# Another order of the slots in the attention stage of a decoder layer on one core

**Profile.** The page is one execution under the profiler, slowest core; times in us unless marked ns, Lnnn a source line. Parts: engine busy times, 40 slices in busy tenths (PEclk is TensorE's granted clock), DMA queues, the critical chain, the costliest instruction groups (busy, mean ns, idle before and its releaser), DMA issues.

```text
span 437.6 us, 8506 instructions
## 1 busy us (share of the span) xinstructions
PE 355.7 (81%) x2402; PEld 231.0 (53%) x2415; DVE 280.9 (64%) x834; ACT 175.9 (40%) x498; POOL 192.0 (44%) x377
## 2 busy tenths in 40 slices
PE   2638588878987986987998599887989999999791
PEld 1223356656654764766667455444445555555450
DVE  3424257656877767686876876788566666666422
ACT  1211224433543432334444244434455556555404
POOL 9700014312211366531662344436775666656323
PEclk9999969979988788896989779999999999999896
DMA  4763734575617523130112000102211111110063
GB/s 100 167 184 94 214 90 111 181 225 153 186 66 219 181 81 87 32 103 28 41 52 97 2 18 18 50 13 79 76 54 50 45 44 44 42 45 30 19 199 96
DMA packets 53197, 39.56 MB, mean 90 GB/s; under 512 B 7623, under 2 KB 46632, under 8 KB 53147
## 3 DMA queue, kind: packets, MB, share of 16 engines
q1 hardware_dynamic: 50881, 34.33, 28.1%
q0 software_dynamic: 2272, 4.69, 3.2%
HBM read 26.05 MB, written 12.69 MB: 89 GB/s over the span
## 4 chain that ended last, share of the span: by engine, by line
PE 45%; DVE 23%; issue 8%; DMA 6%; POOL 6%; SPq 5%; ACT 5%; another core or an unknown queue 2%; ACTq 0%; POOLq 0%; DVEq 0%
PE pT L1468 6%; PE pS L1468 6%; PE pM L1479 3%; DVE negmax L921 3%; PE pM L1276 2%; PE pT L1445 2%; PE pT L1300 2%; PE pO L1459 2%; DVE PT L1052 2%; POOL rstd L602 2%; PE pS L1290 2%; PE pO L1313 2%; DMA X<-in_x 2%; PE pS L1469 1%
## 5 line engine op out<-in xcount | busy, mean ns | idle before, releaser
L700 POOL DMA_INDIRECT ys<-sim_rhs,row_dest x39 | 40.7, 1045 | 41.7 <-ACT sim_rhs L855 39.9
L921 DVE TENSOR_REDUCE negmax<-pS 128x4 f32<-128x512 f32 x64 | 43.2, 679 | 19.5 <-PE pS L1290 19.3
L755 ACT ACTIVATE PT<-pT 128x512 f32<-128x512 f32 x64 | 38.1, 595 | 43.9 <-PE pT L1300 43.0
L1290 PE MATMUL pS<-Kdiag,Qst 128*128 128x512 f32 x64 | 42.8, 678 | 13.4 <-DMA Qst<-parts_scr 12.9
L1468 PE MATMUL pT<-W,XH 128*128 (+1 forms) x94 | 51.1, 625 | 0.2 <-issue 0.2
L1468 PE MATMUL pS<-W,XH 128*128 (+1 forms) x94 | 49.0, 603 | 0.0
L1052 DVE TENSOR_TENSOR PT<-pT,PT 128x512 f32<-128x512 f32 x47 | 32.4, 690 | 24.6 <-PE pT L1469 11.4
L600 POOL TENSOR_SCALAR vareps<-meanvar 128x1 f32<-128x1 f32 x32 | 7.3, 227 | 88.9 <-DVE meanvar L950 88.7
L839 ACT COPY XH<-pO 128x384 f32<-128x384 f32 x47 | 22.5, 479 | 48.1 <-PE pO L1461 42.2
L1479 PEld LDWEIGHTS pM<-W,XH 128*128 128x128 f32 x188 | 28.0, 191 | 21.2 <-issue 17.5
L622 POOL DMA_INDIRECT xs<-X,slot x32 | 33.5, 1045 | 8.3 <-issue 6.0
(11 more groups left out here) (264 smaller groups left out, 834.0 us busy)
## 6 DMA issues: line engine op xcount, KB each, us to landing
parts_scr<-qk_hi SPq DMA_DIRECT2D x16, 256.0 KB, 2.9
W<-in_L_ffn_w SPq DMA_DIRECT2D x16, 256.0 KB, 3.2
Kdiag<-parts_scr SPq DMA_DIRECT2D x64, 48.0 KB
Qst<-parts_scr SPq DMA_DIRECT2D x32, 96.0 KB
Kst<-parts_scr SPq DMA_DIRECT2D x32, 96.0 KB
Qdiag<-parts_scr SPq DMA_DIRECT2D x64, 48.0 KB
sim_add<-xs SPq DMA_DIRECT2D x39, 65.0 KB
parts_scr<-qk_lo SPq DMA_DIRECT2D x8, 256.0 KB, 3.4
```

Of the source, the lines that this page charges most:

```text
L700: pool.indirect_dma_start(ys.ap(), bass.IndirectOffsetOnAxis(ap=row_dest[:, k:k + 1], axis=0), YO[:, i % RING, :], None).then_inc(s_ysc[i ...
L755: act.activation(PT[:, u % 3, :], pT[:, 0, :], ACT.Exp, scale=SCALE).then_inc(p_sb, 1)
L921: dve.tensor_reduce(out=negmax[:, b % 2, HG * j:HG * (j + 1)], in_=pS[:, u % 2, :].rearrange("p (g k) -> p g k", g=HG), axis=AX.X, op=ALU.max,
L1290: pe.matmul(pS[:, u % 2, :], Qst[:, (b // 2) % 2, j, (b % 2) * P:(b % 2 + 1) * P], Kdiag[:, b % 2, j, :, :], start=True, stop=True).then_i ...
```

**Starting point.**

- time, median of three runs: 437.2 us (435.69 to 444.21)
- the profiled execution: 439.32 us, span 437.6 us
- busy over the span: PE 355.7, DVE 280.9, POOL 192.0, ACT 175.9 us
- exponentials of units 0 to 63 (L755) start: from 42.0 to 240.7 us
- PE busy of 20 us, 40 to 60 / 100 to 120 / 160 to 180 / 240 to 260 us: 13.25 / 18.15 / 15.73 / 14.91 us
- DVE busy in the same stretches: 8.39 / 16.22 / 13.19 / 14.77 us
- granted clock of TensorE there: 0.95 / 1.00 / 0.82 / 0.74
- PE busy of 100 us, 300 to 400 us (tiles of the experts): 94.47 us

**Reference program.**

```python
def decoder_layer(x, ctx):                       # x (16,128,128), ctx (16,120,128), float32
    Q, K, V = circulant(x, wq), circulant(x, wk), circulant(x, wv)      # 16 heads of 8
    a = softmax(einsum("bqhd,bkhd->bhqk", Q, K) / sqrt(8))
    x = layernorm(x + circulant(einsum("bhqk,bkhd->bqhd", a, V), wo))
    sim = (x @ w1)[:, :, None] + (ctx @ w2)[:, None, :] + einsum("bid,bjd->bij", x * w3, ctx) + b
    hq = softmax(sim, 2) @ ctx
    hc = softmax(sim.max(2), 1) @ x              # one row for each sequence
    x = layernorm(x + concat([x, hq, x * hq, x * hc]) @ W_qv + b_qv)
    s = softmax(x @ gate_w.T); idx = top_k(s + gate_b, 2)
    def swiglu(h): g, l = min(h[::2], 7), clip(h[1::2], -7, 7); return g * sigmoid(1.702 * g) * (l + 1)
    routed = sum over the 2 experts e of idx: s[e] * (swiglu((x@w1[e]+b1[e]) * (x@w3[e]+b3[e])) @ w2[e] + b2[e])
    shared = swiglu((x@sw1+sb1) * (x@sw3+sb3)) @ sw2 + sb2
    return layernorm(x + routed + shared)
```

**Patch.** The same instructions are issued in another order; the work and the tiles stay. The projections of a group move from slots -4, -3, 0 (counted from 16 slots ahead of the group's first unit) to -4, -2, 2, and step 0 goes to the front of its slot on TensorE and ScalarE; the spills move from -2 and 1 to -1 and 3. Within a slot SyncE's rows of maxima now come first. The Q stacks are issued three slots earlier, the K stacks one. The six bias loads of slot 7 are put in slots 7, 11 and 15, the two columns of biases in 21, and the shared expert's weights in 13. The routing's count moves from step 7 to step 13 for the first two groups, and with it their scatters by six slots. A group of the shared expert takes 20 slots instead of 18, its last step one place later, and VectorE's step of five operations is split over two slots. The last two experts' up weights are issued in slots 67 and 68 instead of 62 and 63, and TensorE waits for them later.

```diff
 LEAD = 7
-GROUP_STEPS = {-4: 0, -3: 1, 0: 2}
+GROUP_STEPS = {-4: 0, -2: 1, 2: 2}
+SPILL_SLOTS = (-1, 3)
 FIRST_SLOT, LAST_SLOT = -G4 * U - 4, 72
...
 X_SLOTS = {-7: 1, 1: 2, 9: 3}
-SHARED_SLOT, SHARED_SLOTS = 25, 18
+BIAS_SLOTS = {7: 0, 11: 1, 15: 2}
+SHARED_SLOT, SHARED_SLOTS, SHARED_DOWN = 25, 20, 9
 PAD_LOAD = 9
...
 SMALL = 10
-COUNT_STEP, ROUTE_STEPS = 7, 10
-HALVE_SLOTS = {14: E, **{36 + e: e for e in range(E)}}
-UP_SLOTS = {**{15 + 4 * e: e for e in range(E - 2)}, 62: E - 2, 63: E - 1}
-DOWN_SLOTS = {13 + 4 * k: (2 * k, 2 * k + 1) for k in range(E // 2)}
+LATE_COUNT, COUNT_STEP = 7, 13
+ROUTE_STEPS = 10
+HALVE_SLOTS = {22: E, **{36 + e: e for e in range(E)}}
+UP_SLOTS = {**{15 + 4 * e: e for e in range(E - 2)}, 67: E - 2, 68: E - 1}
+DOWN_SLOTS = {17 + 4 * k: (2 * k, 2 * k + 1) for k in range(E // 2)}
 ROUTE_SLOT = 25
-SCATTER_SLOT = ROUTE_SLOT + ROUTE_STEPS
 FFN_SLOT = 67
...
+        def count_step(g):
+            return COUNT_STEP if g < NG - 2 else LATE_COUNT
+
+        def scatter_slot(g):
+            return G4 * U * g + ROUTE_SLOT + count_step(g) + 3
+
         def logit_bank(b):
...
             g, i = divmod(n - SHARED_SLOT, SHARED_SLOTS)
-            return (g, i // 2) if 0 <= g < SG and i % 2 == 0 else None
+            if not 0 <= g < SG or i % 2 or i == 16:
+                return None
+            return (g, 8) if i == 2 * SHARED_DOWN else (g, i // 2)
...
             for n in range(FIRST_SLOT, LAST_SLOT + 1):
+                if n >= -3 and n % U == 1 and (n + 3) // U < B:
+                    max_rows((n + 3) // U)
                 for g in range(NG):
-                    if n == G4 * U * (g - 1) - 2:
-                        spill(g, 0)
-                    if n == G4 * U * (g - 1) + 1:
-                        spill(g, 1)
+                    for i, at in enumerate(SPILL_SLOTS):
+                        if n == G4 * U * (g - 1) + at:
+                            spill(g, i)
+                if n % (2 * U) == 3 and 0 <= (n + 13) // (2 * U) < B // 2:
+                    q_stack((n + 13) // (2 * U))
+                if n % U == 2 and 0 <= (n + 10) // U < B:
+                    k_diag((n + 10) // U)
+                if n % (2 * U) == 7 and 0 <= (n + 9) // (2 * U) < B // 2:
+                    k_stack((n + 9) // (2 * U))
+                if n % U == 0 and 0 <= n // U + 1 < B:
+                    q_diag(n // U + 1)
                 if n in X_SLOTS:
                     load_x(X_SLOTS[n])
-                if n >= -3 and n % U == 1 and (n + 3) // U < B:
-                    max_rows((n + 3) // U)
-                if n % U == 2 and 0 <= (n + 10) // U < B:
-                    k_diag((n + 10) // U)
-                if n % (2 * U) == 6 and 0 <= (n + 10) // (2 * U) < B // 2:
-                    q_stack((n + 10) // (2 * U))
-                if n % (2 * U) == 0 and 0 <= n // (2 * U) + 1 < B // 2:
-                    k_stack(n // (2 * U) + 1)
-                if n % U == 0 and 0 <= n // U + 1 < B:
-                    q_diag(n // U + 1)
-                if n == 7:
-                    row = 0
-                    for routed, shared in ((b1, sb1), (b3, sb3), (b2, sb2)):
-                        for src in (routed.rearrange("e (r p) -> (e r) p", p=P), shared.rearrange("(r p) -> r p", p=P)):
-                            sp.dma_start(bias_f[row:row + src.shape[0], :], src).then_inc(s_biasf, 16)
-                            row += src.shape[0]
+                if n in BIAS_SLOTS:
+                    k = BIAS_SLOTS[n]
+                    routed, shared = ((b1, sb1), (b3, sb3), (b2, sb2))[k]
+                    row = sum(BROWS[:k])
+                    for src in (routed.rearrange("e (r p) -> (e r) p", p=P), shared.rearrange("(r p) -> r p", p=P)):
+                        sp.dma_start(bias_f[row:row + src.shape[0], :], src).then_inc(s_biasf, 16)
+                        row += src.shape[0]
+                if n == 21:
                     for to, src in ((b1_col, sb1), (b3_col, sb3)):
                         sp.dma_start(to[:], src.rearrange("(c p l) -> p c l", c=2, l=2)).then_inc(s_bcol, 16)
+                if n == 13:
                     sp.wait_ge(c_pool, 4)
                     sp.dma_start(xs.ap()[DUMMY:DUMMY + P, :], pad_row[:]).then_inc(s_pad, 16)
-                if n == 11:
                     up_weights(E, s_w_shared)
...
                 if n in UP_SLOTS:
-                    if n >= SHARED_SLOT + SHARED_SLOTS * SG:
+                    if UP_SLOTS[n] >= E - 2:
                         sp.wait_ge(f_ps, 9 * SG)
...
                 for g in range(NG - 1):
-                    if 0 <= n - (G4 * U * g + SCATTER_SLOT) < 2 * G4:
-                        scatter(g, n - (G4 * U * g + SCATTER_SLOT))
+                    if 0 <= n - scatter_slot(g) < 2 * G4:
+                        scatter(g, n - scatter_slot(g))
                 if n % U == 0 and 0 <= n // U < B:
...
                 for g in range(SG):
-                    if n == SHARED_SLOT + SHARED_SLOTS * (g + 1) + 4:
+                    if n == SHARED_SLOT + SHARED_SLOTS * g + 2 * SHARED_DOWN + 4:
                         add_shared(g)
...
                     pool.tensor_scalar(W2[:, e * I:(e + 1) * I], W2[:, e * I:(e + 1) * I], 0.5, None, ALU.mult).then_inc(w2_half, 1)
-                if n == 10:
+                if n == 24:
...
                         pool.tensor_copy(bparts[:, part, :], bias_f[:]).then_inc(bias_step, 1)
-            for i in range(LAST_SLOT + 1 - (G4 * U * (NG - 2) + SCATTER_SLOT), 2 * G4):
+            for i in range(LAST_SLOT + 1 - scatter_slot(NG - 2), 2 * G4):
                 scatter(NG - 2, i)
...
             def front(n):
+                if group_step(n) and group_step(n)[1] == 0:
+                    group(*group_step(n))
                 early = [c for c in chain_steps(n) if c[1] in EARLY]
...
                     copy_logits((n - 13) // U)
-                if group_step(n):
+                if group_step(n) and group_step(n)[1]:
                     group(*group_step(n))
...
                                              op1=ALU.mult).then_inc(f_out, 1)
+
+            def shared_hidden(g, i):
+
+                c, step = i // 4, i % 4
+                done = 9 * g + i
+                if i < 8 and step == 3:
                     dve.wait_ge(f_th, 2 * g + c + 1)
...
                     weights(g)
-                elif k == COUNT_STEP:
+                elif k == count_step(g):
                     first_rows(g)
-                elif k == COUNT_STEP + 1:
+                elif k == count_step(g) + 1:
                     choice_rows(g)
...
                     shared_products(*shared_use(n - 1))
+                if shared_use(n - 2):
+                    shared_hidden(*shared_use(n - 2))
                 if n == EARLY_TILES:
...
                     routing(NG - 1, k)
-                    if k == COUNT_STEP + 1:
+                    if k == LATE_COUNT + 1:
                         padding_rows()
...
                 steps = chain_steps(n)
+                if group_step(n) and group_step(n)[1] == 0:
+                    group(*group_step(n))
                 if 0 <= n + LEAD < U * B:
...
                     logits((n - 13) // U)
-                if group_step(n):
+                if group_step(n) and group_step(n)[1]:
                     group(*group_step(n))
...
                 for g in range(NG - 1):
-                    if n == G4 * U * g + ROUTE_SLOT + COUNT_STEP:
+                    if n == G4 * U * g + ROUTE_SLOT + count_step(g):
                         counts(g)
...
                     pe.wait_ge(s_w_up, 16 * 2 * (E - 2))
-                    pe.wait_ge(s_w_last, 16 * 2 * 2)
                     pe.wait_ge(s_w_down, 16 * E)
...
                     counts(NG - 1)
+                if m == NA:
+                    pe.wait_ge(s_w_last, 16 * 2 * 2)
                 if m in (NA, NA + NE):
```

**Estimate beforehand.** TensorE was taken to bound the attention stage, with short waits from slot order; six kinds of wait summed to 19.9 us, half of which, about 10 us, off 437.2 us gave 427.5 us, range 420 to 437 us.

**Outcome.** The kernel now needs 3.2% less time.

| | before | after |
|---|---|---|
| time, median | 436.44 us (434.05 to 444.21, 4 runs) | 421.61 us (420.62 to 423.07, 4 runs) |
| ratio, 95% interval | | 0.9681 (0.9621 to 0.974) |
| span of the profiled execution | 437.6 us | 421.3 us |
| TensorE busy / not busy over the span | 355.7 / 81.9 us | 347.6 / 73.7 us |
| granted clock, mean | 0.925 | 0.96 |

The change makes the kernel 14.8 us faster by the medians, and 13.4 us from the lowest time before to the lowest after.

A forecast was written before the change was run, and what follows sets the result against it.

The forecast's parts named there:

- TensorE's waits set the pace: Attention stage: TensorE is busy for over four fifths; the rest is mostly short waits made by the order of the slots.
- six kinds of them go (19.9 us): TensorE's waits where the diff acts: Q stacks, rows of maxima, shared down product, count (two waits), transposes of x; together 19.9 us.
- Half of the 19.9 us: Not all of the priced waits come back; half was taken, about 10 us off 437.2 us.
- The kinds at the boundaries of the groups: Waits for Q stacks behind a spill and diagonal blocks 6.5 us, rows of maxima 2.5 us, transposes of x 2.1 us.
- the count's wait of 2.0 us behind the K projection: The count waits another 2.0 us behind the K projection; it moves to slots without that projection.
- 3.2 us of the counts: The count shares a bank with the transposed maxima, costing 3.2 us; it moves to slots without them.
- 3.6 us of the long shared step: VectorE's long shared step holds the shared expert's down product up for 3.6 us.
- VectorE then sets the pace in places: After the change VectorE, with little slack, sets the pace in places, so not all 19.9 us come back; no separate size.
- The waits add up: Six kinds of TensorE wait were priced one by one and summed to 19.9 us.
- The split of VectorE's long shared step: Shared expert: with the step split and the last step a place later, most of the 3.6 us wait goes.
- shared steps in the tail: The two last sequences' chain through the tail stays, now with shared steps and scatters inside it; no size given.
- Scatters that leave the slots of the halving: Scatters leave half of the slots with the halving of weights, of which 0.88 us pieces stand on the chain.

**Why the prediction was right in direction and range, and where its steps failed.**

**The main cause.** Most of the gain comes from the moved projections, spills and loads of Q and K: the waits of TensorE at the boundaries of the groups go. With them alone the kernel took 428.25 us against 442.39 us before (ratio 0.9647; the whole change 0.9681, and 0.9673 on a second chip). From the lowest time before to the lowest after they gained 9.2 us, and 9.7 us on another chip with one of the moves left out; the whole change gained 13.4 and 11.3 us. Neither half carries it: SyncE's new queue order alone gave 2.6 us by the medians and 3.2 us by the lowest times, the later projections and spills (with step 0 in front) alone 2.6 and 4.2 us. With the queue order alone the waits at the one bank pM at each group's boundary stay (2.1 us for ScalarE's copy of x, 2.0 us for the count behind the K projection), and 5.2 us of waiting stay at the scores that read the Q stacks. With the later projections alone the boundaries get quicker (units 12 to 18 take 14.8 instead of 19.5 us), but TensorE still waits 6.7 us for the Q stacks; a later spill now stands ahead of them in the old order of the queue, which would explain it but was not varied by itself. Over units 0 to 34 the halves win 4.0 and 5.2 us, both together 10.9 us.

**TensorE's waits set the pace, and six kinds of them go (19.9 us).** This held: of these six 1.2 us are left in the changed kernel, the wait for the rows of maxima, which was 2.5 us; 1.1 us stay at the scores that read the Q stacks, where it was 6.5 us.

**Half of the 19.9 us comes back, 10 us, so 427.5 us.** (The prediction writes 427.5 for 437.2 less 10, which is 427.2.) Measured were 14.8 us and 421.61 us, inside the range of 420 to 437 us near its lower end. The mis-sized term is this half, taken alike from every kind. The kinds at the boundaries of the groups, the Q stacks, the rows of maxima and the transposes of x, were priced at 11.1 us, and the moves that act on them also took the count's wait of 2.0 us behind the K projection; half of these 13.1 us is 6.6 us, and the moves gave 9.2 to 14.1 us. Left are 3.2 us of the counts and 3.6 us of the long shared step; the counts gave nothing on top of the moved loads, and the shared steps alone gave nothing. In the changed kernel these moves and the rest win time between units 32 and 48 (49.96 us, 56.32 us with the loads alone) and lose over half of it behind the last exponential (200.2 us, 196.4 us with the loads alone). At the last exponential the changed kernel was 19.6 us ahead, close to the whole 19.9 us and not half, and the tail gave 3.3 us back.

**VectorE then sets the pace in places.** This held: TensorE's wait for the normalized X1, which VectorE makes, grew from 3.9 to 11.7 us. TensorE's time not busy fell from 81.9 to 73.7 us, 8.2 us, near the 10 us forecast; that agreement is luck, as the next point shows.

**The clock, of which the prediction says nothing.** Half of the 16.3 us between the spans is busy time of TensorE (355.7 to 347.6 us), while the mean granted clock rose from 0.925 to 0.96. Between units 4 and 20 TensorE was busy for 38.01 us at a clock of 0.85 before and 33.37 us at 1.00 after. Either level of the clock is 2.4 or 1.2 GHz; 0.85 is a mix of the two. This does not show that the clock made the kernel faster. Two kernels, with only the counts and only the shared steps moved, are the kernel before up to slot 25; there TensorE was busy for 34.87 and 34.74 us at 0.92, and units 4 to 20 took 44.57 and 43.73 us, 44.26 us before: TensorE was busy for some 3 us less and waited for about as much longer. In two executions of the changed kernel units 0 to 4 took 9.81 us at a clock of 1.00 and 9.80 us at 0.64. So the split of a gain into busy and idle time does not tell its cause here. Useless matmuls in the two early waits of the kernel before changed neither the clock (0.86 between units 4 and 20) nor the time (ratio 0.9992), but one wait of 3.0 us stayed.

The Trainium skill, "TensorE: Matmul & The Clock Gate", section "Part 1: The HAM clock gate", says that the clock follows how busy TensorE has been recently and that where it changes varies from run to run. Two executions of the changed kernel agree with the second: they had mean clocks of 0.96 and 0.923, with spans of 421.3 and 423.4 us; much of the lower clock of the second fell into the start, ahead of the first exponential (0.79, TensorE busy for 19.61 of 40.83 us). The Trainium skill, "Perfetto Trace Analysis", section "Tensor Engine Instruction (MATMUL, LD_WEIGHTS)", says that the end of a TensorE instruction in a profile is modelled; no run here measures how far off it is.

**The waits add up.** The prediction priced each kind by itself. They do not add. The moved counts alone gave 5.5 us by the medians, nothing by the lowest times, and nothing on top of the moved loads (428.58 against 428.25 us). Added to the moved loads they made units 32 to 48 2.5 us shorter and units 48 to 63 2.5 us longer: there a wait of 2.4 us for the count went, and that for VectorE's rows of cross-attention grew from 1.3 to 3.7 us.

**The split of VectorE's long shared step is worth most of 3.6 us.** The wait went, and the way from unit 41 to 42 shrank from 9.5 to 2.8 us, but the time didn't follow. With the shared expert's slots alone the kernel took 443.47 us against 442.39 us: its second group's last step moved behind the last exponential, into a tail where it stands on the chain, and the way from there to the end grew from 196.9 to 200.3 us (200.2 us in the changed kernel). The prediction named shared steps in the tail, but gave them no price of their own.

**Scatters that leave the slots of the halving help.** No run shows that. GpSimd's share of the chain was 6 per cent before and 9 and 6 per cent in two profiles of the changed kernel; in the first of these two scatters of 1.10 and 0.99 us stand on it between the roots of the norms, ahead of the last unit.

**The rival, diagonal blocks of K too late for a new group's first scores (446 us), did not occur.** All waits of the scores in the changed kernel from 40 to 240 us are 1.1 us, with no releaser named, against some 15 us that the rival asked for.

**What to carry to other kernels.**

In a software pipeline of slots, price a wait by what stands behind it: taken away, it can turn up as a wait for the next busy engine, as the 2.4 us for the count did at VectorE. Look at every boundary for two things at once, the steps that share a bank and the order of the one queue that feeds the next group, and move both. Before a longer wait is put down to an edit, check that it lies behind the first moved instruction: in two kernels here waits of 8.3 and 8.7 us, 6.5 us before, lay for the most part ahead of it. A step that is spread over more slots ends later, so check whether its last part falls into the tail, where it stands on the chain.

**What was not expected of the hardware.**

Half of the gain between the profiled spans appeared as busy time of TensorE at a higher granted clock, and yet stretches of the same program took the same time at different clocks: units 4 to 20 of the kernel before 44.26 us at 0.85, and 44.57 and 43.73 us at 0.92 in two kernels that are equal to it up to there. Five filler matmuls in the two most visible waits did not bring the clock back. Some stretches repeat closely: units 12 to 18 took 14.8 us in both profiles of the changed kernel, on two chips; others differ, as units 28 to 34 with 18.7 and 19.9 us, while 19 executions of the kernel before on one chip ran from 433.85 to 444.13 us.
